# Four linear-attention layers: another order of TensorE's queue, k ahead of v, one xhat on ScalarE, eps in the denominator's column

**Profile.** How to read it: one execution, slowest core, us unless ns; L and a number is a source line. 1 busy time by engine, 2 the same in 40 slices (tenths; PEclk the granted TensorE clock), 3 DMA queues, 4 the chain that set the end, 5 groups by cost and what they waited for, 6 DMA issues and landing times.

```text
span 129.7 us, 2572 instructions; the slowest of 8 cores (128.9 to 129.7 us)
## 1 busy us (share of the span) xinstructions
PE 117.7 (91%) x884; PEld 107.5 (83%) x884; DVE 93.7 (72%) x316; ACT 75.2 (58%) x189; POOL 44.2 (34%) x67
## 2 busy tenths in 40 slices
PE   6886989899969999998998899999999996999980
PEld 6785879699869999997896787879797995999970
DVE  0097167728796999976767989999988986887032
ACT  4433575556533659768891777769492931874220
POOL 5124709870783700023743505042333042000011
PEclk9999999999999999999999999999999999999999
DMA  3999996442899995000000000000000000000001
GB/s 111 209 304 303 318 348 215 178 144 104 265 297 247 313 320 186 0 3 0 0 8 0 0 0 0 3 5 0 3 0 0 5 0 0 0 0 5 0 0 40
DMA packets 2463, 12.75 MB, mean 98 GB/s; under 512 B 273, under 2 KB 529, under 8 KB 2194
## 3 DMA queue, kind: packets, MB, share of 16 engines
q1 hardware_dynamic: 2450, 12.59, 32.3%
HBM read 12.46 MB, written 0.13 MB: 97 GB/s over the span
## 4 chain that ended last, share of the span: by engine, by line
PE 62%; DVE 15%; DMA 9%; POOL 4%; issue 4%; SPq 2%; ACT 2%; POOLq 0%; DVEq 0%
DMA expert<-in_expert 9%; PE bank L382 9%; PE bank L483 9%; PE bank L387 8%; PE bank L383 8%; POOL rs L370 4%; PE bank L604 4%; PE bank L635 3%; PE bank L611 3%; DVE xhat L354 2%; DVE st L339 2%; PE bank L376 2%; PE bank L660 2%; DVE hg L1019 2%; PE bank L688 2%
## 5 line engine op out<-in xcount | busy, mean ns | idle before, releaser
L370 POOL TENSOR_TENSOR rs<-ve,minus_half 128x1 f32<-128x1 f32 x20 | 11.7, 586 | 55.4 <-DVE ve L347 55.2
L1115 DVE SCALAR_TENSOR_TENSOR p<-bank,router,g 128x256 f32<-128x256 f32 x32 | 15.2, 480 | 10.5 <-ACT g L815 10.0
L815 ACT ACTIVATE g<-bank,router 128x256 f32<-128x256 f32 x32 | 14.9, 473 | 12.6 <-PE bank L387 12.5
L382 PE MATMUL bank<-x1hi,w1hi 128*128 128x256 f32 x64 | 21.0, 328 | 1.1 <-ACT g L815 0.7
L1333 POOL TENSOR_TENSOR w1lo<-expert,w1hi 128x512 fp32r<-128x512 f32 x14 | 17.8, 1291 | 6.3 <-ACT w1hi L763 6.3
L483 PE MATMUL bank<-expert,p 128*128 128x128 f32 x128 | 19.3, 274 | 0.0
L387 PE MATMUL bank<-x1lo,w1hi 128*128 128x256 f32 x64 | 18.0, 281 | 0.0
L383 PE MATMUL bank<-x1hi,w1lo 128*128 128x256 f32 x64 | 17.9, 280 | 0.0
L483 PEld LDWEIGHTS bank<-expert,p 128*128 128x128 f32 x128 | 16.8, 190 | 0.1
L392 PE MATMUL bank<-mean_of 128*128 128x128 f32 x98 | 14.8, 295 | 1.0 <-POOL euler L1316 1.0
L392 PEld LDWEIGHTS bank<-mean_of 128*128 128x128 f32 x98 | 13.8, 213 | 1.0 <-POOL euler L1316 1.0
(11 more groups left out here) (213 smaller groups left out, 284.7 us busy)
## 6 DMA issues: line engine op xcount, KB each, us to landing
expert<-in_expert SPq DMA_DIRECT2D x7, 768.0 KB, 9.4
tern<-in_tern SPq DMA_DIRECT2D x1, 2816.0 KB, 19.1
att_w<-in_att_w SPq DMA_DIRECT2D x1, 1536.0 KB, 10.7
late<-in_late SPq DMA_DIRECT2D x1, 887.5 KB, 16.4
expert<-in_expert SPq DMA_DIRECT2D x1, 512.0 KB, 6.3
router<-in_router SPq DMA_DIRECT2D x1, 264.0 KB, 6.6
first<-in_first SPq DMA_DIRECT2D x1, 256.0 KB, 3.4
second<-in_second SPq DMA_DIRECT2D x1, 256.0 KB, 4.1
```

The source lines that it names most:

```text
L370: nc.gpsimd.tensor_tensor(rs[:, t:t + 1], ve[:, t:t + 1], minus_half[:, 0:1], ALU.pow).then_inc(steps.sem, 1)
L382: nc.tensor.matmul(dst, whi, xhi, start=start, stop=False)
L815: nc.scalar.activation(g[:, s % 2, :], gate_bank[s % 2][:, 0:N], ACT.Gelu_apprx_tanh, bias=router[:, at:at + 1]).then_inc(moe_gelu, 1)
L1115: nc.vector.scalar_tensor_tensor(out=p[:, e % 2, j, :], in0=up_bank[s % 2][:, 0:N], scalar=router[:, at:at + 1], in1=g[:, s % 2, :], op0=A ...
```

**Old kernel.**

| | us |
|---|---|
| median of 2 runs | 132.45 |
| the two runs | 131.23 and 133.67 |
| the profiled execution's own time | 131.51 |
| its span, slowest core | 129.7 |
| spans of the 8 cores | 128.9 to 129.7 |

**Computes.**

```python
x = ln(x + gated_mean_attention(x))        # block 1
x = ln(x + moe_ffn(x))                     # block 2: 8 experts, top 2
x = ln(x + conv_then_attention(x))         # block 3, below
x = ln(x + ternary_ffn(x))                 # block 4

# block 3: NH = 16 heads of 8, four layers
h = layernorm(conv(gelu(conv(x))) + x, ln0_g, ln0_b)
for i in range(4):
    q = gelu(h @ Wq + bq) + 0.21           # 256 x 128
    k = gelu(h @ Wk + bk) + 0.21
    v = h @ Wv + bv
    q_r, k_r = rope(q), rope(k)            # c * cos + swapped pairs of c * sin
    kmean = mean(k, tokens)
    z = 1 / (q . kmean, per head, + 1e-6)
    kv = k_r^T v / 256, per head (8 x 8 blocks)
    h = layernorm((q_r @ kv) * z + h, g, b)
f = gelu(h @ W1 + b1) @ W2 + b2
out = layernorm(f + h)
```

**Change tried.** TensorE's queue in a layer is put in a new order and takes in the transposes of `xhat` for the layer. k is scaled before v, in two operations. The `xhat` of tile 0 becomes a DVE subtraction (`cen`) and a ScalarE multiplication. The swap of k's pairs is one operation with a reversed inner axis, and the rotation's two parts lie side by side (`kcs`, `qcs`). GpSimd's sum `kr0` and the shifted q (`qp`) go; 0.21 and eps come by a product with a constant (`c21`) and a second column (`kmh_eps`). The two `hF` operations become one. The fillers beside the transposes of `xhat` go, except after the last layer.

```diff
+CONV_NORM = "sum0 sum1 stats0 stats1 aggr0 eps0 cen0 aggr1 eps1"
+ATT_NORM = "oz0 sum0 oz1 stats0 sum1 aggr0 eps0 stats1 cen0 aggr1 eps1"
+TO_KV = "k0 v0 apply1 k1 v1"
...
-        kmean, den = small_bank[:, 0:1], small_bank[:, 32:32 + T * HEADS]
+        kmean, den = small_bank[:, 0:1], kv_bank[0][:, 2 * D:2 * D + T * HEADS]
...
# TensorE
-                pe.wait_ge(q_scaled, i + 1)
-                for t in range(T):
                     pe.wait_ge(was_act.sem, was_act.after(f"nF{t}"))
                     for n in range(2):
                         mm = nc.tensor.matmul(q_bank[t][:, tile(n)], q_w[:, i, tile(n)], nF[:, tile(t)], start=True, stop=True)
                     mm.then_inc(m.sem, 1)
...
-                pe.wait_ge(pool.sem, pool.after("kr0"))
-                nc.tensor.matmul(kvm_bank[:, 0:D], kr0[:], kv_p[:, 0, D:2 * D], start=True, stop=False)
-                pe.wait_ge(vec.sem, vec.after("k1", 2))
-                nc.tensor.matmul(kvm_bank[:, 0:D], kc[:, 1, :], kv_p[:, 1, D:2 * D], start=False, stop=False)
-                nc.tensor.matmul(kvm_bank[:, 0:D], ks[:, 1, :], kv_p[:, 1, D:2 * D], start=False, stop=True).then_inc(m.sem, 1)
+                def kv_product(t):
+                    pe.wait_ge(was_vec.sem, was_vec.after(f"v{t}"))
+                    pe.wait_ge(vec.sem, vec.after(f"kcs{t}", 1))
+                    for n in range(2):
+                        mm = nc.tensor.matmul(kvm_bank[:, 0:D], kcs[:, t, n, :], kv_p[:, t, D:2 * D],
+                                              start=(t == 0 and n == 0), stop=(t == T - 1 and n == 1))
+                    return mm
+
+                def denominator(t):
+                    pe.wait_ge(act.sem, act.after(f"q{t}"))
+                    return nc.tensor.matmul(den[:, t * HEADS:(t + 1) * HEADS], qg[:, t, 0, :], kmh[:], start=False, stop=(t == T - 1))
...
+                xhat_turned(0, was_act, "x0")
+                k_mean(0)
+                xhat_turned(1, was_vec, "apply1")
+                pe.wait_ge(q_scaled, i + 1)
+                q_made(0)
+                kv_product(0)
+                q_made(1)
+                k_mean(1).then_inc(m.sem, 1)
+                kv_product(1).then_inc(m.sem, 1)
+
+                pe.wait_ge(set_pool.sem, set_pool.after("c21"))
+                pe.wait_ge(vec.sem, vec.after("kmh_eps"))
+                nc.tensor.matmul(den.rearrange("p (t h) -> p t h", t=T), c21[:], kmh_eps[:].unsqueeze(1).to_broadcast([P, T, HEADS]),
+                                 start=True, stop=False)
+                for t in range(T):
+                    mm = denominator(t)
                 mm.then_inc(m.sem, 1)
                 pe.wait_ge(vec.sem, vec.after("kvm"))
+                output(0)
+                h_turned(0)
+                output(1)
+                h_turned(1)
...
-                turn(pe, m, xhat, turn_bank, vec, warm=q_bank[0])
+            turn(pe, m, xhat, turn_bank, vec, warm=q_bank[0])
# ScalarE
+                act.wait_ge(vec.sem, vec.after("cen0"))
+                act.wait_ge(pool.sem, pool.after("rstd", 0))
+                nc.scalar.mul(xhat[:, 0, :], cen[:], rs[:, 0:1]).then_inc(m.sem, 1)
+                for t in range(T):
+                    act.wait_ge(vec.sem, vec.after(f"k{t}"))
+                    nc.scalar.activation(kg[:, t, :], kv_p[:, t, 0:D], ACT.Gelu).then_inc(m.sem, 1)
+                    act.wait_ge(turned.sem, turned.after(f"hT{t}"))
+                    nc.scalar.copy(nF[:, tile(t)], turn_bank[t][:, tile(t)]).then_inc(m.sem, 1)
...
-                            nc.scalar.activation(qp[:, tile(1)], qg[:, tile(1)], ACT.Identity, bias=offset[:, 0:1]).then_inc(m.sem, 1)
...
+                nc.scalar.activation(hF[:], nF[:], ACT.Identity, scale=col("gain", i), bias=col("shift", i)).then_inc(m.sem, 1)
# DVE
+                def part(n, t):
+                    dve.wait_ge(pool.sem, pool.after("rstd", t))
                     dve.wait_ge(pe.sem, pe.after("kv", t))
+                    at = slice(n * D, (n + 1) * D)
+                    nc.vector.scalar_tensor_tensor(out=kv_p[:, t, at], in0=kv_bank[t][:, at], scalar=rs[:, t:t + 1],
+                                                   in1=kv_w[:, i, (2 + n) * D:(3 + n) * D], op0=ALU.mult, op1=ALU.add).then_inc(m.sem, 1)
+                def centre(t):
+                    dve.wait_ge(m.sem, m.after(f"aggr{t}"))
+                    nc.vector.tensor_scalar(cen[:], sums[t], mv[:, t, 0:1], None, ALU.subtract).then_inc(m.sem, 1)
...
-                    for odd in range(2):
-                        nc.vector.scalar_tensor_tensor(out=ks[:, t, odd::2], in0=kg[:, t, 1 - odd::2], scalar=0.21, in1=sin_t[:, t, odd::2],
-                                                       op0=ALU.add, op1=ALU.mult).then_inc(m.sem, 1)
+                    nc.vector.scalar_tensor_tensor(out=in_pairs(kcs[:, t, 1, :]), in0=in_pairs(kg[:, t, :])[:, :, ::-1], scalar=0.21,
+                                                   in1=in_pairs(turn_t[:, t, 1, :]), op0=ALU.add, op1=ALU.mult).then_inc(m.sem, 1)
...
+                nc.vector.scalar_tensor_tensor(out=qcs[:, 0], in0=qg[:, 0], scalar=0.21, in1=turnF[:, 0],
+                                               op0=ALU.add, op1=ALU.mult).then_inc(m.sem, 1)
                 dve.wait_ge(pe.sem, pe.after("kmean"))
+                for dst, plus in ((kmh, "head21"), (kmh_eps, "head21_eps")):
+                    nc.vector.scalar_tensor_tensor(out=dst[:], in0=late[:, LATE["head"]], scalar=kmean, in1=late[:, LATE[plus]],
+                                                   op0=ALU.mult, op1=ALU.add).then_inc(m.sem, 1)
+                for n, name in enumerate(("q1", "qsw1")):
+                    dve.wait_ge(act.sem, act.after(name))
+                    nc.vector.scalar_tensor_tensor(out=qcs[:, 1, n, :], in0=qg[:, 1, n, :], scalar=0.21, in1=turnF[:, 1, n, :],
+                                                   op0=ALU.add, op1=ALU.mult).then_inc(m.sem, 1)
                 dve.wait_ge(pe.sem, pe.after("kvm"))
                 nc.vector.tensor_tensor(kvm[:], kvm_bank[:, 0:D], late[:, LATE["headmask"]], ALU.mult).then_inc(m.sem, 1)
-                turned_q(1, 1)
-                dve.wait_ge(pe.sem, pe.after("den", 1))
-                nc.vector.tensor_scalar(z[:], den, 1e-6, None, ALU.add).then_inc(m.sem, 1)
-                dve.wait_ge(m.sem, m.after("den"))
-                nc.vector.reciprocal(z[:], z[:]).then_inc(m.sem, 1)
+                dve.wait_ge(pe.sem, pe.after("den"))
+                nc.vector.reciprocal(z[:], den).then_inc(m.sem, 1)
# GpSimd
-                nc.gpsimd.tensor_tensor(kr0[:], kc[:, 0, :], ks[:, 0, :], ALU.add).then_inc(m.sem, 1)
-                pool.wait_ge(act.sem, act.after("q0"))
-                nc.gpsimd.tensor_scalar(qp[:, tile(0)], qg[:, tile(0)], 0.21, None, ALU.add).then_inc(m.sem, 1)
```

More of the change, by code:

```diff
@@ L73 @@
             ("h1_s", FC), ("h2_s", FC), ("gain", L + 1), ("shift", L + 1), ("bq", L), ("swap", P), ("head", HEADS),
-            ("head21", HEADS), ("headmask", D), ("cos_t", T * D), ("sin_t", T * D), ("cosF", N), ("sinF", N),
+            ("head21", HEADS), ("head21_eps", HEADS), ("headmask", D), ("turn_t", T * 2 * D), ("turnF", 2 * N),
             ("ln2_g", D), ("ln2_b", D), ("w3_s", D))
@@ L119, in norm_steps, with named @@
     return [(f"{n}{t}", 1) for n, t in order((*before, "stats", "aggr", "eps"))] + [(f"{n}{t}", 1) for t in range(T) for n in ends]
+def named(order):
+    return [(n, 1) for n in order.split()]
 def handed_pe(i):
-    return [*([("sumT", T), ("kv", T)] if i < L else []), ("hT", T)]
+    return [("sumT", T), ("kv", T)] if i < L else [("hT", T)]
 def handed_act(i):
-    return [("sumF", T), ("nF0", 1), ("k0", 1), ("nF1", 1), ("k1", 1)] if i < L else [("lastF", T)]
+    return [("sumF", T), *named("x0 k0 nF0 k1 nF1")] if i < L else [("lastF", T)]
+CONV_NORM = "sum0 sum1 stats0 stats1 aggr0 eps0 cen0 aggr1 eps1"
+ATT_NORM = "oz0 sum0 oz1 stats0 sum1 aggr0 eps0 stats1 cen0 aggr1 eps1"
+TO_KV = "k0 v0 apply1 k1 v1"
 def build(nc, a, out):
@@ L171, in build @@
         warm = sb("warm", [P, 4])
-        offset = sb("offset", [P, 1])
+        c21 = sb("c21", [P, P])
+        kmh_eps = sb("kmh_eps", [P, HEADS])
         st = sb("st", [P, T, 6])
@@ L244, in build @@
         kg = sb("kg", [P, T, D])
[L245 to L250, removed]
+        kcs = sb("kcs", [P, T, 2, D])
+        qg = sb("qg", [P, T, 2, P])
+        qcs = sb("qcs", [P, T, 2, P])
         kmh = sb("kmh", [P, HEADS])
-        kr0 = sb("kr0", [P, D])
-        qp = kv_t[:].rearrange("p t d -> p (t d)")
+        cen = sb("cen", [P, D])
         kvm = sb("kvm", [P, D])
@@ L276, in build @@
         set_pool = Steps(sem("set_pool"), *[(name, 1) for name in ("mean_of", "half", "euler", "ones", "pads", "x2pad", "warm",
-                                                                   "offset", "centred")])
+                                                                   "c21", "centred")])
```

(131 more changed lines are left out.)

5 lines of the change are left out of this document (removed).

**After the run.** New time over old: 1.040, so slower.

| | before | after |
|---|---|---|
| median, us | 132.23 (10 runs) | 137.62 (11 runs) |
| fastest run, us | 131.23 | 136.03 |
| profiled execution, its own time, us | 131.51 | 136.28 |
| its span, slowest core, us | 129.7 | 134.5 |
| lowest mean granted clock of a core | 0.994 | 0.983 |

The ratio is 1.040, with a 95% interval of 1.035 to 1.046: slower, and outside the range of the prediction. In some executions, whatever the kernel, some cores show a lower granted clock and the time is longer (132.23 is the median with one of 144.64 us among the ten); the ratios here leave those executions out.

A forecast was written before the change was run, and what follows sets the result against it. It took each layer's q-to-outputs stretch as bound by TensorE's queue, then ScalarE's Gelus and DVE's kvm: +0.05 to 0.1 us a layer, 0.2 to 0.4 in all on 132.45, giving 132.7 us, range 131.0 to 134.0.

The forecast's parts named there:

- little moves ahead of the q products: Before each layer's q products: transposes still queue behind GpSimd's second power; tile 1 put about 0.1 us later.
- gain back the passes that are added to its queue: TensorE, q to outputs: added passes cost +0.24 and about +0.2 us, against 0.35 us saved.
- k's rotation ready in time: In each layer, k's rotation is ready sooner, one swap instead of two; part of the 0.35 us saved.
- the denominator leaves the place before kvm: In TensorE's queue, the denominator's products no longer precede kvm; part of the 0.35 us, though overlapping DVE's kvm of 0.29.
- the kvm that the prediction had named: DVE, before the outputs: kvm, behind both q1 operations, ends near 89.35; outputs start near 89.40 instead of 89.27.
- the predicted chain through tile 1's q Gelus: q1 products end near 88.15, two Gelus take 0.62 us, `qs1` runs near 88.8, ahead of kvm.
- the other side: Four layers: TensorE's queue alone sets the stretch; 0.3 us gained a layer, handovers 0.2: 130.4 us; over 2% faster: 0.07.

**Why the prediction was wrong.**

It forecast 132.7 us, within 131.0 to 134.0 and so no change; measured were 137.6, 4.0% more. Two causes, both shown by runs; 0.66 us of the second stays in part open:

1. **The addresses of the tiles, about 2.4 of the 4.0 points.** The new constants moved every later on-chip tile by 608 bytes. In the stage of the experts (the second block), where no instruction was changed, a small DVE operation beside a GpSimd operation then took 0.33 us instead of 0.16. The routing weights' product behind it (`wts`) came 0.07 us after the start of GpSimd's next 1.28 us operation (`w1lo`) instead of 0.14 ahead of it, and took 1.25 us instead of 0.17. TensorE idled 2.8 us instead of 1.5, and behind that four of eight cores ran at a granted clock of 0.5 for some 3 us. With 32 more bytes of padding and nothing else the changed kernel took 133.75 us, 1.016 of before; the unchanged kernel, padded by 608 bytes to the same addresses, took 134.57, 1.024 of before (1.014 to 1.035). Padded by 32 bytes the unchanged kernel stayed at 1.002. The prediction had no step for this, and that is the first that failed: its sum took the time outside the layers as fixed, and put what moved tiles can do at nothing. Which property of the addresses decides between the short and the long durations stays open; the offset within 64 bytes is excluded, that within 128 is not, and one core of eight of the kernel padded by 608 bytes kept the short ones (0.16 and 0.17 us).

   The Trainium skill, GPSIMD Engine Reference, section Key points, says that GpSimd shares its SBUF interfaces with VectorE and contends with DVE instructions in a two-port mode or with two SBUF inputs. By that, `wts`, with two SBUF inputs, contends with `w1lo`: the trace agrees (1.25 us beside the 1.28 of `w1lo`, and 0.17 when it started ahead). The Trainium skill, TensorE: Matmul & The Clock Gate, section Part 1, says that idleness of TensorE lowers its clock to 1.2 GHz: the granted clock of 0.5 behind the hole agrees on four cores; the other four kept the full clock behind the same hole.

2. **The order of TensorE's queue, 1.32 of the 2.09 us that the four layers lost.** The layers took 30.61 us instead of 28.52; they are the other 1.6 points.
   - The prediction said that little moves ahead of the q products. From GpSimd's power for the norm to the first q product it was 7.87 us against 7.62 in all four layers, 0.25 more: small, but not in the sum, which added nothing for it. ScalarE's xhat instead of DVE's was worth 0.12 us in all four.
   - The second step that failed: between the first q product and the outputs the prediction had TensorE gain back the passes that are added to its queue, for +0.05 to 0.1 us a layer (its own figures, 89.40 against 89.27, make it 0.13). Measured were 12.97 us against 11.23 in the four layers, +0.43 a layer, and +0.38 in the one that the prediction took (3.19 against 2.81). It had k's rotation ready in time; DVE's scaling of k and v of tile 1 stands before it, and the k.v product, now directly behind q of tile 0, waited 0.2 us for it. With q of tile 1 put back between them (and 32 bytes of padding) the layers took 1.32 us less than with the padding alone, all of it in this stretch, and the kernel 132.73 us instead of 133.75.
   - That the denominator leaves the place before kvm, the masked k.v product, was a gain on paper. It used to fill TensorE's wait for kvm: the outputs started 0.06 us after kvm was done. Now it starts later, behind `kmh_eps` and one product more, and the outputs start 0.17 us after kvm is done: they waited for TensorE itself, not for the kvm that the prediction had named. Leaving that one product (`c21`) out gave 0.34 us, and then kvm was the limit (done at 89.34, outputs at 89.40), so the predicted chain through tile 1's q Gelus was the second, not the first.
   - In one of the layers 0.17 us more passed between the outputs and the next power (2.58 against 2.41); its first statistics started 0.39 us behind the start of the operation before it, instead of 0.21. No run explains it.
   - With the order and DVE's xhat both put back, 0.66 us remained: 0.36 ahead of the q products, 0.21 between them and the outputs, 0.09 behind. The added `c21` product and the two added passes of the k.v product lie in the 0.21; for the 0.36 the split of DVE's scaling of k and v (0.60 us for two operations, 0.48 for one) is argued, not shown.

The gain of 2 us that the prediction named as the other side had no part in the result. A slower outcome had a chance of 0.07 there, but no mechanism and no price.

**What to carry to other kernels.**

Cut the span at events that both kernels have before explaining a difference: more than half of this one (2.7 of 4.8 us) lay in a stage that the change never touched. When a change adds or resizes on-chip tiles, run it once more with another padding; it costs one line, and here it was worth 2.4%. And in an in-order queue, put first the product whose operands come first: count when each operand arrives behind its producer's own queue, not when the producer's inputs would allow it. Here that was worth 1.32 us in four layers.

**What was not expected of the hardware.**

- The same 128x2 DVE operation beside the same GpSimd operation took 0.16 or 0.33 us, depending on the addresses of the tiles (with 608 bytes of padding 0.33 on 7 of 8 cores).
- A 128x16 DVE product took 0.17 us when it started 0.14 us ahead of a 128x512 GpSimd subtraction, and 1.25 us when it started 0.07 us behind.
- An idle stretch of 2.8 us of TensorE was followed by half the granted clock on 8 of 15 cores, in two profiled executions; one of 1.5 us at the same place, on none of the 49 other cores.
